# 64-row score products on two row halves and four raw key buffers in the second cross attention of a perceiver kernel

## The diff under test

Each 128-row tile of queries now stacks four blocks of 32 rows: rounded part and remainder of the queries for the first 512 keys in rows 0 to 63, and the same for the last 512 keys in rows 64 to 127. The raw keys are loaded to match: for 64 context columns each group of 32 is placed in two 32-row blocks of each row half, with 512 keys per half. A product has 64 rows of contraction and 512 columns; the two halves go to different banks. Rounded keys and remainders are separate operands (`kd`, `klo_of`), each of 128 rows; the remainder overwrites the raw keys in their buffer. There are four raw buffers instead of two, freed by the score products. The queries are made in quarters (four of 256 columns, then two pairs of 512), with two operations per engine for each. The division by 16 and the sign move into the mask operation, which takes the minimum and writes `nmax` directly. A tiny exponential stands ahead of the stage on ScalarE. Keys and contexts are all requested before the expert weights.

```diff
@@ -54,10 +54,12 @@
 SLOTS = 4
 SLOTS_C = 8
 CAP = P
-KD_AHEAD = 3
+KD_AHEAD = 2
 KEYS_VECTOR = 6
-DQ_BANKS = (6, 7, 4, 5)
+DQ_BANKS = (6, 7, 4, 5, 6, 7)
+DQ_QUARTERS = ((0,), (1,), (2,), (3,), (4, 6), (5, 7))
 HALVES = 4
+KEY_SLOTS = 4
 PTD = 8
 MASKED = -1e20
 HIDDEN = -1e30
@@ -140,8 +142,8 @@
         winv = sb("winv", [P, 8])
         wprow = sb("wprow", [P, C])
 
-        gbd = sb("gbd", [P, 2, P])
-        block4 = sb("block4", [P, HG // 2])
+        gbd = sb("gbd", [P, P])
+        low_rows = sb("low_rows", [P, 2])
         wvo = sb("wvo", [P, G, C])
         at_wkp = nc.sbuf_base
         wkp = sb("wkp", [P, KC, C])
@@ -286,11 +288,42 @@
 
         od = arena_o[:, 512:1024].rearrange("p (g n) -> p g n", g=G)
 
-        qd_hi = nc.alloc_sbuf_tensor_at("sb_qd_hi", [P, HALVES, B, HG // 2, N], F32R, offset=at_w)
+        qd = nc.alloc_sbuf_tensor_at("sb_qd", [P, 2 * HALVES, B, 2, N], F32R, offset=at_w)
         kd = nc.alloc_sbuf_tensor_at("sb_kd", [P, HALVES, S], F32R, offset=at_w + 4 * 4096)
-        qd_lo = nc.alloc_sbuf_tensor_at("sb_qd_lo", [P, HALVES, B, HG // 2, N], F32R, offset=at_q)
-
-        kraw = xnt[:, :, :, :].rearrange("p a k n -> p (a k n)")[:, 0:4096].rearrange("p (a s n) -> p a s n", a=2, s=2)
+
+        kraw_of = [a.rearrange("p (s n) -> p s n", s=2) for a in
+                   (xnt[:, :, :, :].rearrange("p a k n -> p (a k n)")[:, 0:2048],
+                    xnt[:, :, :, :].rearrange("p a k n -> p (a k n)")[:, 2048:4096], arena_q[:, 0:2048], arena_q[:, 2048:4096])]
+        klo_of = [nc.alloc_sbuf_tensor_at(f"sb_klo{i}", [P, 2, S], F32R, offset=at)
+                  for i, at in enumerate((at_xnt, at_xnt + 4 * 2048, at_q, at_q + 4 * 2048))]
+
+        def key_sem(n):
+
+            return (f"ctxt{n % 2}", f"ctx{n % KEY_SLOTS}")[n % KEY_SLOTS // 2]
+
+        def keys_landed(n):
+
+            return 64 * (n // KEY_SLOTS + 1) + (16 if n % KEY_SLOTS >= 2 else 0)
+
+        gbd4 = mat("attn").rearrange("p k n -> p (k n)").rearrange("p (r n) -> p r n", r=PAIRS)
+
+        def dq_columns(i):
+
+            n = len(DQ_QUARTERS[i])
+            return bk(DQ_BANKS[i])[:, 0:n * T * P].rearrange("p (b n) -> p b n", b=n * B)
+
+        def dq_rows(i, h):
+
+            at = dq_place(DQ_QUARTERS[i][0])
+            return qd[:, at:at + len(DQ_QUARTERS[i]), :, h, :].rearrange("p a b n -> p (a b) n")
+
+        def dq_place(quarter):
+
+            return sum(DQ_QUARTERS, ()).index(quarter)
+
+        def dq_count(quarter):
+
+            return 1 + (quarter if quarter < 4 else 4 + quarter % 2)
         smd = prob[:, :, 0:S]
         ptd = [pt[:, :, :, :].rearrange("p a k n -> p (a k n)")[:, i * 1024:(i + 1) * 1024] for i in range(4)] + \
               [arena_u[:, 0:1024], arena_u[:, 1024:2048], arena_o[:, 1024:2048], wqt[:, :, :].rearrange("p k n -> p (k n)").bitcast(F32)]
@@ -432,11 +465,14 @@
             def load_keys_d(n):
 
                 b, g = divmod(n, G)
-                if n >= 2:
-                    sp.wait_ge(sem["kd_lo"], 2 * (n - 1))
-                src = ctxt_in[b][g * P:(g + 1) * P, :].rearrange("(s p) n -> p s n", s=2)
-                for i in range(2):
-                    sp.dma_start(kraw[i * N:(i + 1) * N, n % 2, :, :], src).then_inc(sem[f"ctxt{n % 2}"], 16)
+                if n >= KEY_SLOTS:
+                    sp.wait_ge(sem["sd_psum"], PAIRS * (n - KEY_SLOTS + 1))
+                for j in range(2):
+                    src = ctxt_in[b][g * P:(g + 1) * P, j * 512:(j + 1) * 512].rearrange("(r p) n -> p r n", r=PAIRS)
+                    for i in range(2):
+                        at = j * N + i * 32
+                        dst = kraw_of[n % KEY_SLOTS].rearrange("p s (r n) -> p (s r) n", r=2)[at:at + 32, :, :]
+                        sp.dma_start(dst, src).then_inc(sem[key_sem(n)], 16)
 
             def load_ctx_d(b):
 
@@ -450,14 +486,18 @@
             load_keys_d(1)
             load_ctx_d(0)
 
+            sp.wait_ge(sem["z_psum"], 1)
             load_keys_d(2)
+            load_keys_d(3)
             load_ctx_d(1)
-            for n in range(3, 7):
-                load_keys_d(n)
-                load_expert(E + (n - 3) // 2, ((n - 3) % 2,))
+            load_keys_d(4)
+            load_keys_d(5)
             load_ctx_d(2)
+            load_keys_d(6)
             load_keys_d(7)
             load_ctx_d(3)
+            for n in range(E, E + 2):
+                load_expert(n)
             sp.wait_ge(sem["sd_psum"], TILES_D)
             for n in range(E + 2, E + SLOTS):
                 load_expert(n)
@@ -607,17 +647,18 @@
             pool.wait_ge(sem["rstd_ready"], 4)
             pool.wait_ge(sem["norm_out"], 3)
             for n in range(TILES_D // 2):
+                raw = kraw_of[n // 2 % KEY_SLOTS][:, n % 2, :]
                 if n >= KD_AHEAD:
 
+                    pool.wait_ge(sem["kd_lo"], n)
                     if n % 2 == 0:
-                        pool.wait_ge(sem[f"ctxt{n // 2 % 2}"], 32 * (n // 4 + 1))
+                        pool.wait_ge(sem[key_sem(n // 2)], keys_landed(n // 2))
                     if n >= HALVES:
 
                         pool.wait_ge(sem["sd_psum"], 2 * (n - HALVES + 1))
-                    pool.wait_ge(sem["kd_lo"], n)
-                    pool.tensor_copy(kd[:, n % HALVES, :], kraw[:, n // 2 % 2, n % 2, :]).then_inc(sem["kd_hi"], 1)
+                    pool.tensor_copy(kd[:, n % HALVES, :], raw).then_inc(sem["kd_hi"], 1)
                 pool.wait_ge(sem["kd_hi"], n + 1)
-                pool.tensor_tensor(kd[N:P, n % HALVES, :], kraw[N:P, n // 2 % 2, n % 2, :], kd[N:P, n % HALVES, :].bitcast(F32),
+                pool.tensor_tensor(klo_of[n // 2 % KEY_SLOTS][:, n % 2, :], raw, kd[:, n % HALVES, :].bitcast(F32),
                                    ALU.subtract).then_inc(sem["kd_lo"], 1)
             pool.wait_ge(sem["kd_lo"], TILES_D // 2)
 
@@ -792,6 +833,8 @@
             act.wait_ge(sem["z_in"], 1)
             act.activation(xl[:, :, :], xa[:, :, :], ACT.Gelu).then_inc(sem["z_done"], 1)
 
+            act.activation(tiny[:, 8:9], tiny[:, 0:1], ACT.Exp, scale=0.0)
+
             def ptd_evac(k):
 
                 act.wait_ge(sem["ptd_psum"], 2 * k + 1)
@@ -802,28 +845,30 @@
 
             def keys_hi(n):
 
-                act.wait_ge(sem[f"ctxt{n // 2 % 2}"], 32 * (n // 4 + 1))
-                if n >= HALVES:
-
-                    act.wait_ge(sem["sd_psum"], 2 * (n - HALVES + 1))
-                act.activation(kd[:, n % HALVES, :], kraw[:, n // 2 % 2, n % 2, :], ACT.Copy).then_inc(sem["kd_hi"], 1)
+                act.wait_ge(sem[key_sem(n // 2)], keys_landed(n // 2))
+                act.activation(kd[:, n, :], kraw_of[n // 2][:, n % 2, :], ACT.Copy).then_inc(sem["kd_hi"], 1)
+
+            def queries_low_rows(i):
+
+                act.wait_ge(sem["qf_psum"], i + 1)
+                for h in range(2):
+                    ins = act.activation(dq_rows(i, h), dq_columns(i), ACT.Copy, scale=low_rows[:, h:h + 1])
+                ins.then_inc(sem["qd_hi"], 1)
 
 
             for n in range(KD_AHEAD):
                 keys_hi(n)
-            for half in range(HALVES):
-                act.wait_ge(sem["qf_psum"], half + 1)
-                for h in range(HG // 2):
-                    ins = act.activation(qd_hi[:, half, :, h, :], bk(DQ_BANKS[half])[:, 0:T * P].rearrange("p (b n) -> p b n", b=B),
-                                         ACT.Copy, scale=block4[:, h:h + 1])
-                ins.then_inc(sem["qd_hi"], 1)
+            for quarter in range(4):
+                queries_low_rows(quarter)
 
             for k in range(TILES_D + 2):
                 if k >= 2:
                     ptd_evac(k - 2)
+                if k < 2:
+                    queries_low_rows(4 + k)
                 if k < TILES_D:
                     act.wait_ge(sem["sm_ready"], k + 1)
-                    act.activation(smd[:, k % 2, :], smd[:, k % 2, :], ACT.Exp, bias=nmax[:, k:k + 1], scale=1.0 / 16.0,
+                    act.activation(smd[:, k % 2, :], smd[:, k % 2, :], ACT.Exp, bias=nmax[:, k:k + 1], scale=-1.0,
                                    accum_out=sums[:, k, 0:1]).then_inc(sem["expd_done"], 1)
 
 
@@ -1156,12 +1201,9 @@
 
             def aux_evac():
                 v.wait_ge(sem["small_psum"], 3)
-                for half in range(2):
-                    heads4 = block8[:, 4 * half:4 * half + 4].unsqueeze(2).broadcast_to([P, HG // 2, DH1])
-                    for i in range(2):
-                        v.tensor_tensor(gbd[:, half, i * N:(i + 1) * N].rearrange("p (h d) -> p h d", d=DH1),
-                                        bk(5)[:, half * N:(half + 1) * N].rearrange("p (h d) -> p h d", d=DH1), heads4, ALU.mult)
-                v.tensor_tensor(block4[:, :], block8[:, 0:HG // 2], block8[:, HG // 2:HG], ALU.add)
+                v.tensor_tensor(gbd[:, :].rearrange("p (h d) -> p h d", d=DH1), bk(5)[:, 0:P].rearrange("p (h d) -> p h d", d=DH1),
```

(54 more changed lines are left out.)

## The computation

```python
x = x + _L1_xattn_ref(_layernorm(x, axis=-1), ctx_1024, ctx_1024, mask, Wq, Wk, Wv, Wo, bo)

def _L1_xattn_ref(q, k, v, mask, Wq, Wk, Wv, Wo, bo):   # HEADS 16, HEAD_DIM 16, EMBED 256
    qh = jnp.einsum('nqhd,ed->nqhe', qh, Wq)
    kh = jnp.einsum('nkhd,ed->nkhe', kh, Wk)
    vh = jnp.einsum('nkhd,ed->nkhe', vh, Wv)
    energy = jnp.einsum('nqhd,nkhd->nhqk', qh, kh)
    energy = jnp.where(mask == 0, jnp.float32(-1e+20), energy)
    attention = jax.nn.softmax(energy / jnp.float32(EMBED ** 0.5), axis=3)
    out = jnp.einsum('nhqk,nkhd->nqhd', attention, vh)
    out = out.reshape(N, qlen, EMBED)
    return out @ Wo.T + bo
```

## The kernel as it stood

| what | value |
|---|---|
| time, median of 3 runs | 509.57 us (507.22 to 509.6) |
| profiled execution: its time, its span | 506.15 us, 504.4 us |
| mean granted TensorE clock | 0.939 of 2.4 GHz |
| busy over the span: PE, DVE, ACT, POOL | 430.5, 358.8, 200.2, 117.3 us |
| DVE mask and maximum (L1423), 128x1024 | 32 times, 1214 ns each |
| DVE scaling of the maximum (L1425), 128x1 | 154 ns each, 31 in the stretch 296 to 380 us |
| DVE evacuation of a turned half (L1433), 128x512 | 688 ns each |
| ACT exponential (L826), 128x1024 | 32 times, 1150 ns each |
| POOL remainder of keys (L620), 64x1024 | 16 times, 2376 ns each |
| POOL rounding of keys (L618), 128x1024 | 13 times, 1043 ns each |
| PE score products (L2086), 128x512 | 128 in all, from 294.7 to 377 us |

### Profiler output for the unedited kernel

How to read it: one execution, slowest core, us unless ns; L and a number is a source line. 1 busy time by engine, 2 the same in 40 slices (tenths; PEclk the granted TensorE clock), 3 DMA queues, 4 the chain that set the end, 5 groups by cost and what they waited for, 6 DMA issues and landing times.

```text
span 504.4 us, 8478 instructions
## 1 busy us (share of the span) xinstructions
PE 430.5 (85%) x3279; PEld 336.5 (67%) x3279; DVE 358.8 (71%) x893; ACT 200.2 (40%) x399; POOL 117.3 (23%) x118
## 2 busy tenths in 40 slices
PE   5998999999999994208589758999997888899994
PEld 3886888888888892104244436777775554799994
DVE  2886989978776425889731478889886676977772
ACT  1545453526421010125000277666662142366660
POOL 5145098550000000000000286666400100000000
PEclk8999999999999996558799979999999998999998
DMA  7990200000000208990432899784209000039700
GB/s 244 354 253 4 85 0 2 0 1 0 2 1 11 73 0 285 372 344 0 146 122 69 180 266 246 225 231 105 85 1 334 2 1 1 0 106 299 266 1 22
DMA packets 38345, 59.79 MB, mean 119 GB/s; under 512 B 1152, under 2 KB 31376, under 8 KB 38304
## 3 DMA queue, kind: packets, MB, share of 16 engines
q1 hardware_dynamic: 38304, 59.23, 38.6%
HBM read 58.97 MB, written 0.26 MB: 117 GB/s over the span
## 4 chain that ended last, share of the span: by engine, by line
PE 66%; DVE 17%; issue 7%; DMA 4%; ACT 3%; POOL 1%; SPq 1%; POOLq 0%; DVEq 0%; ACTq 0%
PE bank L1779 11%; PE scores L1742 9%; PE scores L2086 5%; PE scores L2269 5%; PE bank L2116 3%; PE bank L2287 3%; PE scores L2101 3%; PE scores L1761 2%; PE bank L2101 2%; PE scores L1634 2%; PE scores L2287 2%; DMA sb_xnt<-in_ctxt 2%; DMA sb_ctx<-in_ctx 2%; PE scores L2018 1%; PE bank L1795 1%
## 5 line engine op out<-in xcount | busy, mean ns | idle before, releaser
L826 ACT ACTIVATE sb_prob<-sb_prob,sb_nmax 128x1024 f32<-128x1024 f32 x32 | 36.8, 1150 | 28.8 <-DVE sb_nmax L1425 28.8
L555 POOL TENSOR_TENSOR sb_rstd<-sb_var,sb_half 128x2 f32<-128x2 f32 (+1 forms) x5 | 3.8, 765 | 178.0 <-DVE sb_var L959 120.7
L1634 PE MATMUL scores<-sb_identb 128*128 128x512 bf16 x101 | 29.1, 453 | 14.7 <-DVE sb_pt L1321 12.8
L1742 PE MATMUL scores<-sb_cols_hi,sb_qs 128*128 128x512 f32 x128 | 39.0, 406 | 1.3 <-ACT sb_prob L711 1.1
L709 ACT ACTIVATE sb_prob<-scores,sb_nmax 128x1024 f32<-128x1024 f32 x16 | 17.8, 1114 | 54.7 <-DVE sb_nmax L1066 54.7
L1423 DVE CUSTOM_DVE_ANT_0 sb_prob<-scores,sb_maskb 128x1024 f32<-128x1024 f32 x32 | 38.8, 1214 | 0.6 <-PE scores L2086 0.6
L620 POOL TENSOR_TENSOR sb_kd<-sb_xnt,sb_kd 64x1024 fp32r<-64x1024 f32 x16 | 37.9, 2376 | 1.9 <-DVE sb_xl L965 0.9
L1634 PEld LDWEIGHTS scores<-sb_identb 128*128 128x128 bf16 x101 | 11.2, 114 | 30.3 <-issue 20.7
L1060 DVE TENSOR_REDUCE sb_mx<-scores 128x1 f32<-128x1024 f32 x16 | 19.6, 1224 | 13.6 <-PE scores L1747 13.5
L1779 PE MATMUL bank<-sb_pt,sb_ctx 128*128 128x256 f32 x128 | 29.0, 379 | 0.0
L2086 PE MATMUL scores<-sb_kd,sb_qd_hi 128*128 128x512 f32 x64 | 24.5, 466 | 4.5 <-DVE sb_qd_lo L1407 4.0
(11 more groups left out here) (512 smaller groups left out, 1176.1 us busy)
## 6 DMA issues: line engine op xcount, KB each, us to landing
sb_xnt<-in_ctxt SPq DMA_DIRECT2D x16, 512.0 KB, 6.8
sb_ctx<-in_ctx SPq DMA_DIRECT2D x6, 1024.0 KB, 11.3
sb_ring<-in_w1b SPq DMA_DIRECT2D x4, 1024.0 KB, 8.1
sb_ring<-in_w2b SPq DMA_DIRECT2D x4, 1024.0 KB, 8.8
sb_wA<-in_w1b SPq DMA_DIRECT2D x4, 1024.0 KB, 5.2
sb_wA<-in_w2b SPq DMA_DIRECT2D x4, 1024.0 KB, 7.9
sb_ring<-in_w2a SPq DMA_DIRECT2D x3, 1024.0 KB, 7.6
sb_ring<-in_w1a SPq DMA_DIRECT2D x2, 1024.0 KB, 7.3
```

The costliest lines, as they stand in the source:

```text
L826: act.activation(smd[:, k % 2, :], smd[:, k % 2, :], ACT.Exp, bias=nmax[:, k:k + 1], scale=1.0 / 16.0, accum_out=sums[:, k, 0:1]).then_inc ...
L1634: mm(bank, identb[:, :], identb[:, :].unsqueeze(1).broadcast_to([P, 4, P]), start=True, stop=True)
L1742: mm(bk(j), qs[k % 2][:, part, c, :], columns[:, c, j * 512:(j + 1) * 512], start=n == 0, stop=n == 3 * KC - 1)
```

## Expected

TensorE, without idle time in the steady part, was taken as the bound, the limit then moving to VectorE with some waits. 8.5 us on the tiles and 3.5 at the start, together 12, gave 497.5 us, range 493 to 504.

## On the chip

New time over old: 0.9888, so faster.

The kernel after takes 501.14 us (median of 20 runs, 498.9 to 505.85) and the kernel before, on the same chips, 507.34 us (20 runs): a ratio of 0.9888, 95% interval 0.9866 to 0.9909, so about 5.7 us or 1.1% faster; the interval leaves no doubt of the sign, but the gain is under 2%. In its profiled execution the span is 497.1 us instead of 504.4.

What follows compares the result with a forecast made beforehand.

Steps and rivals of the forecast that it cites:

- the first scores start 3.5 us earlier: Start of the second cross attention: two key pieces per engine suffice, no third ahead; scores from about 291 instead of 294.68.
- the two row halves run side by side, and the scores cost half: Score products on TensorE: 64-row halves overlap, four take about 0.57 us instead of 1.14, TensorE about 2.04 per tile.
- then 2.3 us per tile, 0.3 saved on each of 28, 8.5 us: Steady tiles: the limit moves to VectorE, 2.19 us per tile without scaling, 2.3 with some waits, against 2.61 before.
- GpSimd "should keep up": Second cross attention: GpSimd, the remaining query work and key transfers were expected to keep pace; no cost was put on them.
- The strongest: Rival, score products: halves run in turn, unhidden weight loads, 0.4 us more per tile, 13 lost, 519 us; slower given 0.04.
- The weaker one: Rival, score products: row halves give no overlap, so only the start is gained, 506 us; no chance of its own given.
- The sum: Whole kernel: 3.5 us at the start and 8.5 us over the tiles make 12 us saved, 497.5 us.

## Looking back

### Why the prediction was right about faster and half wrong about where

**The main cause.** The kernel became about 5.7 us faster (501.14 against 507.34 us, ratio 0.9888), and that gain was made in the first four of the 32 tiles of the attention: from the end of the sublayer ahead to the fourth row maximum it took 22.69 us before and 17.23 after, 5.46 of the stage's 6.2 us. The 28 tiles behind, for which the products were rebuilt, took 72.71 us before and 71.97 after. The kernel before with only two parts of the change, two rounded key pieces ahead of the queries instead of three and the exponential's table loaded early, was already about 3.6 us faster (ratio 0.993), and its fourth maximum stood at 20.06 us. By the trace it was the key piece of these two: the gain is there in full at the first maximum (10.56 us instead of 13.20), and from there to the fourth, where the table load lay, it took 9.50 us with and without the early load. The remaining 2.8 us of the start come, by the trace, from queries made in pieces of two operations per engine instead of four (the first maximum stands at 8.39 us in the whole change) and from the maximum written without a scaling step (0.55 us: with that step back the fourth maximum stood at 17.78); the first of these was not run alone.

**Step: the first scores start 3.5 us earlier.** Right: 11.08 us into the stage before, 7.61 after, 3.47 us. The start gave 5.46 us all the same, because two things were not in the sum. Before, TensorE had stood idle for 4.01 us ahead of the first scores and then ran them at a granted clock of 0.50; the four products took 2.09 us, and VectorE, with its eight query operations done, waited 0.60 us for them. After, it had stood idle for 0.54 us, kept a granted clock of 1.00, and the four products took 0.75. So from the first scores to the first maximum it was 0.78 us instead of 2.11. The other 0.65 us lie between the first maximum and the fourth, 0.55 of them in the scaling step.

**Step: the two row halves run side by side, and the scores cost half.** Right in kind, a little off in size. In the chain, four products of 512 columns took 0.93 to 1.15 us before and take 0.66 after, 0.57 predicted; the four turns right behind them took 0.44 us and now 0.59. So a tile without a wait takes TensorE 2.27 us, where 2.04 were predicted and 2.61 measured before. The Trainium skill says in "TensorEngine Tiling (Array Packing)", section Performance Considerations under PSUM Bottleneck, that packing speeds up TensorE but not the evacuation of its banks, which may then become the bottleneck. This case agrees in so far as TensorE was no longer the limit and a shorter evacuation on ScalarE, of turned halves that are not themselves packed, brought the 28 tiles from 71.97 to 69.33 us; what bound them was a chain through three engines and not the time of the evacuations alone. With half of the score products taken out, the last four tiles fell from 9.87 us only to 9.67.

**Step: then 2.3 us per tile, 0.3 saved on each of 28, 8.5 us.** This is the step that failed: 0.74 us were measured. Two terms were mis-sized.

- *The loop was left out, as if busy time of one engine were the limit.* 2.3 was VectorE's work of 2.19 us and "some waits". But two tiles share two buffers for probabilities and one passage of the chain: row maximum on VectorE, exponential on ScalarE, ScalarE's evacuation of the turned half before, turn on TensorE, VectorE's evacuation, next maximum but one. In the trace of after it is 4.83 us long at its shortest (the exponentials of tiles 26 and 28 start at 362.12 and 366.95), and with VectorE's side work the last four tiles, where GpSimd has finished, take 9.87 us, 2.47 each; before they took 10.41, 2.60 each. So 0.13 us per tile were to be had, not 0.3. It is seen from both sides: with ScalarE's evacuation 0.38 us shorter the four took 9.49, and with the scaling operation put back 10.27. That last number also tells where the loop stood before: 2.57 us per tile, right beneath TensorE's 2.60. Cheaper products without the folded scaling thus gave 0.14 us in four tiles, and the folding gave 0.40 more once the products were cheap. Folding alone was not run; as TensorE waited only 1.2 us in all over the 28 tiles of the kernel before, there was little for it to gain.
- *GpSimd "should keep up" was true and missed the point.* In the trace of after TensorE shows no wait for GpSimd in the 28 tiles. But at 28 times 0.13 the 28 tiles should have gained 3.6 us, and they gained 0.74; with GpSimd's subtraction cut from 1,024 to 32 columns they take 69.16, which is 3.55 less than before. The missing 2.81 us are the price of GpSimd's work beside VectorE's: a sum of 0.23 us took 1.72, a copy of 0.23 us took 1.95, in each case until the subtraction on GpSimd ended. In the kernel before no such operation took more than 0.79 us: by its trace GpSimd's rounding was released by the score products, and the copies fell beside it rather than beside the long subtraction. With four buffers, freed and filled at other times, GpSimd ran back to back after waits for keys of 2.6 and 5.6 us, and the meetings fell otherwise.

**The rivals.** The strongest, row halves one after the other with unhidden weight loads, 519 us, did not happen: the first two of the four products show one record of 0.50 us together. The weaker one, no overlap and only the start gained, 506 us, was wrong about the products (0.66 us instead of 1.14) but nearer to where the gain was made.

**The sum.** 3.5 for the start were 5.46, 8.5 for the tiles were 0.74: together 12 were 6.2. That the time of 501.14 us lies in the range of 493 to 504, in its upper half, owes something to luck. One error covered part of the other, and the 12 us were taken off 509.57 us, where the kernel before measured 507.34 this time: off 509.57 the 5.7 us would have given 503.9, at the edge of the range. The gain is about half of what was forecast, 1.1% where 2.4% were expected; whoever calls two kernels different only from 2% on would call them the same, which had been given a chance of 0.06.

### What to carry to other kernels

When the engine that is 100% busy is to be relieved, first add up the loop that two buffers close, over all engines and in each engine's own order, and divide by the number of tiles in it. In this kernel the loop stood at 2.57 us per tile under TensorE's 2.60, so cheaper products alone could show 0.03 us of the 0.34 that they took off TensorE; the rest came only with a step taken out of the loop (here a scaling of 0.15 us), and after that a shorter step of an engine of 65% busy time was worth more than fewer products. Small operations on VectorE that read two operands, or copy, from on-chip buffers can wait out a whole GpSimd operation, and a change in when buffers come free moves these meetings: the same scaling operation cost 6.0 us over 28 tiles where the loop alone makes it 2.8.

### What the runs showed of the hardware that I had not expected

- VectorE's sum of two on-chip operands (128x64) was held until GpSimd's subtraction ended (1.72 us in the kernel after and 2.31 with the scaling operation put back, instead of 0.23), and a copy between on-chip buffers (128x128) until the end of the rounding or of the subtraction (0.79 and 1.95 us). Beside the subtraction of 340.65 to 343.03 us two element-wise products with one operand in a bank took 0.28 and 0.29 us, as they do elsewhere. The Trainium skill has this as a rule in "SBUF — State Buffer", section "SBUF: two separate sides": VectorE and GpSimd share a pair of ports that one instruction holds to its end, and VectorE wants it for copies in a two-port mode and, against a GpSimd operation that reads the buffer, for two inputs from it. These rows agree, down to the products that were spared.
- GpSimd's subtraction takes 2.38 us on 64 rows by 1,024 and also on 128 rows by 1,024, so the second 64 rows cost it nothing.
- Two row halves of 64 rows do not quite halve the time of four products of 512 columns: 0.66 us against 0.93 to 1.15 for four products of 128 rows.
- Before the first maximum of the attention, TensorE's granted clock was 0.50 in the kernel before, where TensorE had stood idle for 4.01 us, and 1.00 in the kernel after, where it had been 0.54 us. With only the third key piece moved back and the table loaded early it was 0.86, after 2.06 us.
